# Weight maxima and two thirds of the weight quantization ahead of the scans, block scales multiplied behind the quantizers' transposes

**Trace summary.** The page is one execution under the profiler, slowest core; times in us unless marked ns, Lnnn a source line. Parts: engine busy times, 40 slices in busy tenths (PEclk is TensorE's granted clock), DMA queues, the critical chain, the costliest instruction groups (busy, mean ns, idle before and its releaser), DMA issues.

```text
span 89.6 us, 1774 instructions; the slowest of 8 cores (88.8 to 89.6 us)
## 1 busy us (share of the span) xinstructions
PE 76.1 (85%) x636; PEld 63.0 (70%) x636; DVE 64.9 (72%) x148; ACT 51.4 (57%) x115; POOL 52.5 (59%) x72
## 2 busy tenths in 40 slices
PE   2999999999989779394999997999799987992940
PEld 2998887656857567273789995977599974791730
DVE  2473479599993999694999999993379670799421
ACT  0922176858789459989999878777320223222320
POOL 6179990000999996999999999900014780113050
PEclk9999999999999999999999999999999999999999
DMA  1986000001554635000000000000000000000001
GB/s 28 179 235 181 3 0 0 7 7 48 176 91 162 217 93 162 4 0 0 4 7 0 0 0 0 0 0 0 7 0 0 0 0 7 0 4 0 0 1 57
DMA packets 3805, 3.76 MB, mean 42 GB/s; under 512 B 506, under 2 KB 2772, under 8 KB 3796
## 3 DMA queue, kind: packets, MB, share of 16 engines
q1 hardware_dynamic: 3236, 3.17, 12.7%
q10 hardware_dynamic: 560, 0.48, 2.7%
HBM read 3.50 MB, written 0.15 MB: 41 GB/s over the span
## 4 chain that ended last, share of the span: by engine, by line
PE 55%; DVE 19%; ACT 13%; issue 8%; POOL 2%; POOLq 1%; DVEq 0%; ACTq 0%
PE bank L507 29%; PE bank L591 7%; DVE hs L869 4%; ACT bank L424 4%; ACT hc L432 3%; PE bank L604 2%; PE bank L550 2%; PE bank L541 2%; ACT E L416 2%; PE bank L533 2%; PE bank L703 1%; DVE st L892 1%; DVE E L218 1%; PE bank L709 1%; PE bank L527 1%
## 5 line engine op out<-in xcount | busy, mean ns | idle before, releaser
L507 PE MATMUL bank<-ident 128*128 128x128 f32 x206 | 29.7, 296 | 5.2 <-ACT hc L432 3.5
L507 PEld LDWEIGHTS bank<-ident 128*128 128x128 f32 x206 | 25.6, 153 | 8.7 <-ACT hc L432 5.0
L869 DVE TENSOR_TENSOR_SCAN hs<-bank,h0T,dB 128x256 f32<-128x256 f32 x32 | 21.8, 732 | 0.6 <-ACT bank L424 0.5
L320 POOL TENSOR_TENSOR dB<-du,Bbc 128x512 f32<-128x512 f32 x16 | 20.2, 1273 | 0.0
L424 ACT ACTIVATE bank<-delta,negA 128x256 f32<-128x256 f32 x32 | 14.0, 478 | 4.3 <-DVE hs L869 4.3
L218 POOL TENSOR_TENSOR E<-E,duT 128x512 f32<-128x512 f32 x8 | 10.2, 1272 | 0.8 <-ACT E L416 0.7
L507 PE MATMUL bank<-ident,hs 128*128 128x128 f32 x64 | 9.8, 275 | 0.6 <-DVE hs L869 0.6
L416 ACT ACTIVATE E<-bank 128x512 f32<-128x512 f32 x16 | 9.0, 597 | 2.1 <-PE bank L591 2.1
L432 ACT ACTIVATE hc<-bank,Ct 128x256 f32<-128x256 f32 x21 | 8.8, 471 | 1.1 <-PE bank L507 1.1
L507 PE MATMUL bank<-ident,hc 128*128 128x128 f32 x64 | 9.3, 273 | 0.0
L591 PE MATMUL bank<-diagA,rest 64*128 64x256 f32 x64 | 8.7, 399 | 0.3 <-ACT E L416 0.3
(11 more groups left out here) (154 smaller groups left out, 115.3 us busy)
## 6 DMA issues: line engine op xcount, KB each, us to landing
Bbc<-b_rows SPq DMA_DIRECT2D x7, 256.0 KB, 3.5
head<-in_head ACTq DMA_DIRECT2D x1, 320.0 KB, 5.0
Bbc<-b_rows SPq DMA_DIRECT2D x2, 128.0 KB, 3.5
wraw<-in_w_down SPq DMA_DIRECT2D x1, 176.0 KB, 4.6
xs<-in_x SPq DMA_DIRECT2D x1, 128.0 KB, 2.5
xs<-in_x ACTq DMA_DIRECT2D x1, 128.0 KB, 3.3
wraw<-in_w_gate SPq DMA_DIRECT2D x1, 128.0 KB, 4.2
wraw<-in_w_up SPq DMA_DIRECT2D x1, 128.0 KB, 3.9
```

The lines of the kernel that those rows point to most:

```text
L320: nc.gpsimd.tensor_tensor(dB[:, state % HR], du1[:, :, :], row, ALU.mult).then_inc(S["dB_ready"], 1)
L507: return nc.tensor.matmul(out, src, ident[0:m, 0:m], start=start, stop=stop, is_transpose=True)
L869: nc.vector.tensor_tensor_scan(hs[:, state % HSR, dt], bank[DECAY[state % 2]][:, dt * W:(dt + 1) * W], dB[:, state % HR, dt], h0T[:, q, dt ...
```

**Timings so far.**

| | us |
|---|---|
| median of 3 runs (lowest, highest) | 92.94 (91.24, 93.06) |
| profiled execution | 91.42 |
| its span, slowest core (all cores 88.8 to 89.6) | 89.6 |
| busy: TensorE, VectorE, ScalarE, GpSimd | 76.1, 64.9, 51.4, 52.5 |
| VectorE busy in 46 to 52 and 52 to 58 us | 5.93, 5.96 |
| share of the chain that ended last: TensorE, VectorE, ScalarE, GpSimd | 55%, 19%, 13%, 2% |
| granted TensorE clock of that core | 1.000 |

**Reference program.**

```python
def fp4_quant_dequant(x):                      # blocks of 16 along the last dim
    xb = x.reshape(shape[:-1] + (shape[-1] // 16, 16))
    scale = maximum(max(abs(xb), axis=-1, keepdims=True) / 6.0, 1e-12)
    xn = xb / scale
    idx = searchsorted(_MID, abs(xn))          # nearest of 0 .5 1 1.5 2 3 4 6
    return (_GRID[idx] * sign(xn) * scale).reshape(shape)

def fp4_linear(x, w):
    return einsum('bsk,nk->bsn', fp4_quant_dequant(x), fp4_quant_dequant(w))

def ffn(x):                                    # x (4, 512, 128), w_gate/w_up (352, 128), w_down (128, 352)
    h = silu(fp4_linear(x, w_gate)) * fp4_linear(x, w_up)
    return fp4_linear(h, w_down)

x = x + layernorm(mamba_block(layernorm(x)))   # 256 channels, 16 states, scan over the sequence
x = x + layernorm(ffn(layernorm(x)))
```

**Modification.**

- The weights' maxima and reciprocals move to the start: gate and up (768 elements) before VectorE's hT additions, down (352) between them and the convolution taps. The load of w_down has a semaphore of its own. GpSimd multiplies by the reciprocals right after diagA.
- The lifts of gate and up go to an SBUF tile before the scans, and so do their rounding passes; GpSimd multiplies them by the scales once du1 is there, ahead of its first dB. Only part 2 (down) stays between scans.
- The matmuls of the row srb move from steps 15 and 14 to 12 and 14, and at step 16 the accumulation of state 13 comes before the transposes of state 15.
- Quantizers of the tail: the rounded values are transposed without their scales. GpSimd writes the scales spread over their blocks, TensorE transposes them too, ScalarE copies them to SBUF, and VectorE multiplies them in as it reads the transposed values from PSUM. The dummy strings are cut anew, from 70 and 32 to 56, 12, 4, 14, 14.

```diff
-WARM = {"hfqT": 70, "hqT": 32}
+WARM = (56, 12, 4, 14, 14)
...
 @@ GpSimd, start
+            for part in range(3):
+                pool.wait_ge(S["wx_scaled"], 1 if part < 2 else 2)
+                nc.gpsimd.tensor_tensor(blocks(wraw[:, PART[part]]), blocks(wraw[:, PART[part]]), spread(recip_w[:, PBLK[part]]),
+                                        ALU.mult).then_inc(S["wx_ready"], 1)
...
-            pool.wait_ge(S["wx_scaled"], 1)
-            for s in range(3):
-                nc.gpsimd.tensor_tensor(blocks(wraw[:, PART[s]]), blocks(wraw[:, PART[s]]), spread(recip_w[:, PBLK[s]]),
-                                        ALU.mult).then_inc(S["wx_ready"], 1)
+            pool.wait_ge(S["du1_ready"], 1)
+            requantized(0)
+            requantized(1)
...
-                if s in (6, 8, 10):
...
+                if s == 10:
+                    requantized(2)
...
-                nc.gpsimd.tensor_scalar(sc[:, j], amax[:, j], rs345[:, j, 1, 0:1], LEAST, ALU.mult,
+                nc.gpsimd.tensor_scalar(blocks(sc[:, j]), spread(amax[:, j]), rs345[:, j, 1, 0:1], LEAST, ALU.mult,
                                         ALU.max).then_inc(S["sc_ready"], 1)
...
-                nc.gpsimd.tensor_scalar(sc2[:, j], amax2[:, j], 1.0 / 6.0, LEAST, ALU.mult, ALU.max).then_inc(S["sc2_ready"], 1)
-            pool.wait_ge(S["low2_ready"], 1)
-            pool.wait_ge(S["sc2_ready"], 1)
-            nc.gpsimd.tensor_tensor(blocks(hht[:, 0]), blocks(hht[:, 0]), spread(sc2[:, 0]), ALU.mult).then_inc(S["hq_ready"], 1)
+                nc.gpsimd.tensor_scalar(blocks(sc2[:, j]), spread(amax2[:, j]), 1.0 / 6.0, LEAST, ALU.mult, ALU.max).then_inc(S["sc2_ready"], 1)
 @@ ScalarE
+            def lifted(part):
+                act.wait_ge(S["wx_ready"], part + 1)
+                nc.scalar.activation(lifts[:, PART[part]], wraw[:, PART[part]], ACT.Abs, scale=MAGIC).then_inc(S["wM_ready"], 1)
...
+            lifted(0)
             convolved(0, 0)
             convolved(0, 1)
             act.wait_ge(S["z_ready"], 1)
             nc.scalar.activation(flat(zs), bank[BANK["z"]][:, :], ACT.Silu).then_inc(S["zs_ready"], 1)
+            lifted(1)
...
-                if s in (2, 4, 8):
...
+                if s == 8:
...
-            act.wait_ge(S["hfqT_ready"], 1)
-            nc.scalar.activation(flat(hfT), bank[BANK["hfqT"]][:, 0:C * DM], ACT.Copy).then_inc(S["hfT_ready"], 1)
+            act.wait_ge(S["scT_ready"], 1)
+            nc.scalar.activation(scT[:, :], bank[BANK["scT"]][:, 0:C * DM], ACT.Copy).then_inc(S["scT_read"], 1)
...
             for j in range(C):
                 act.wait_ge(S["xn2_ready"], j + 1)
                 nc.scalar.activation(bank[BANK["g", j]][:, 0:F], hhx[:, j], ACT.Abs, scale=MAGIC).then_inc(S["hhM_ready"], 1)
-            for j in range(C):
-                act.wait_ge(S["hqT_ready"], j + 1)
-                nc.scalar.activation(flat(hqT[:, j, 0:NF - 1]), bank[BANK["hqT", j]][:, 0:(NF - 1) * P],
-                                     ACT.Copy).then_inc(S["hqT_act"], 1)
+                act.wait_ge(S["sc2T_ready"], j + 1)
+                f, m = FT[-1]
+                nc.scalar.activation(flat(sc2T[:, j, 0:NF - 1]), bank[BANK["sc2T", j]][:, 0:f], ACT.Copy)
+                nc.scalar.activation(sc2T[0:m, j, NF - 1], bank[BANK["sc2T", j]][0:m, f:f + P],
+                                     ACT.Copy).then_inc(S["sc2T_read"], 1)
 @@ TensorE
             for s in range(1, NS + 3):
+                ahead = s >= 3 and s == NS
+                if ahead:
+                    gathered(s - 3)
                 if s <= NS:
+                    turned_strip(s - 1)
+                if s >= 3 and not ahead:
+                    gathered(s - 3)
...
-                if s in (14, 15):
-                    j = 15 - s
+                if s in (12, 14):
+                    j = (12, 14).index(s)
...
-            warm(Y, WARM["hfqT"])
+            warm(Y, WARM[0])
+            pe.wait_ge(S["sc_ready"], C)
+            for j in range(C):
+                last = transposed(bank[BANK["scT"]][:, tile(j)], sc[:, j])
+            last.then_inc(S["scT_ready"], 1)
+            warm(Y, WARM[1])
             pe.wait_ge(S["wT_read"], 4)
             turned_input()
...
-            warm(Y, WARM["hqT"])
-            for j in range(C):
-                pe.wait_ge(S["hq_ready" if j == 0 else "hq1_ready"], 1)
+            warm(Y, WARM[2])
+            pe.wait_ge(S["scT_read"], 1)
+            turned_scales(0)
+            warm(Y, WARM[3])
+            turned_scales(1)
+            warm(Y, WARM[4])
+            pe.wait_ge(S["sc2T_read"], C)
+            for j in range(C):
+                pe.wait_ge(S["low2_ready"], j + 1)
...
 @@ VectorE
+            dve.wait_ge(S["w_in"], 16 * 4)
+            dve.wait_ge(S["rest_zeroed"], 1)
+            early = slice(0, PBLK[1].stop)
+            link(nc.vector.tensor_reduce(amax_w[:, early], blocks(wraw[:, 0:PART[1].stop]), AX.X, ALU.max,
+                                         apply_absolute_value=True))
+            link(nc.vector.tensor_scalar(recip_w[:, early], amax_w[:, early], NUDGE / 6.0, LEAST * NUDGE, ALU.mult, ALU.max))
+            nc.vector.reciprocal(recip_w[:, early], recip_w[:, early]).then_inc(S["wx_scaled"], 1)
             dve.wait_ge(S["sq_ready"], 1)
...
+            dve.wait_ge(S["wd_in"], 16)
+            late = PBLK[2]
...
             older_taps(0)
             older_taps(1)
...
+            dve.wait_ge(S["wM_ready"], 1)
+            raised(0, lifts[:, PART[0]])
+            lowered(0, lifts[:, PART[0]])
             dve.wait_ge(S["bt_ready"], 1)
...
-            nc.vector.tensor_tensor(blocks(flat(ht)), blocks(flat(ht)), both, ALU.mult).then_inc(S["hfq_ready"], 1)
+            dve.wait_ge(S["hfqT_ready"], 1)
+            dve.wait_ge(S["scT_read"], 1)
+            for j in range(C):
+                nc.vector.tensor_tensor(hfT[:, j], bank[BANK["hfqT"]][:, tile(j)], scT[:, tile(j)],
+                                        ALU.mult).then_inc(S["hfT_ready"], 1)
...
-            nc.vector.tensor_tensor(blocks(hht[:, 1]), blocks(hht[:, 1]), spread(sc2[:, 1]), ALU.mult).then_inc(S["hq1_ready"], 1)
             f, m = FT[-1]
             for j in range(C):
+                dve.wait_ge(S["sc2T_read"], j + 1)
+                dve.wait_ge(S["hqT_ready"], j + 1)
+                nc.vector.tensor_tensor(flat(hqT[:, j, 0:NF - 1]), bank[BANK["hqT", j]][:, 0:(NF - 1) * P],
+                                        flat(sc2T[:, j, 0:NF - 1]), ALU.mult).then_inc(S["hq_ready"], 1)
```

More of the change, by code:

```diff
@@ L111, in program @@
         wt = sb("wt", [P, WW])
+        lifts = sb("lifts", [P, 2 * NF * DM])
         amax_w, recip_w, sc_w = sb("amax_w", [P, WB]), sb("recip_w", [P, WB]), sb("sc_w", [P, WB])
@@ L147, in program @@
         z1, x1, zc, hx = (sb(n, [P, C, DM]) for n in ("z1", "x1", "zc", "hx"))
-        hlift, ht, hfT = (sb(n, [P, C, DM]) for n in ("hlift", "ht", "hfT"))
+        ht, hfT = (sb(n, [P, C, DM]) for n in ("ht", "hfT"))
         gth, hh, hhx, hht = (sb(n, [P, C, F]) for n in ("gth", "hh", "hhx", "hht"))
         hhlift = gth
-        hqT = sb("hqT", [P, C, NF, P])
+        hqT, sc2T = sb("hqT", [P, C, NF, P]), sb("sc2T", [P, C, NF, P])
+        scT = sb("scT", [P, C * DM])
         squares, out = sb("squares", [P, C, DM + 1]), sb("out_sb", [P, C, DM])
@@ L156, in program @@
         shift = sb("shift", [P, C])
-        amax, recip, sc = sb("amax", [P, C, LB]), sb("recip", [P, C, LB]), sb("sc", [P, C, LB])
-        amax2, recip2, sc2 = sb("amax2", [P, C, HB]), sb("recip2", [P, C, HB]), sb("sc2", [P, C, HB])
-        names = ("cols_in head_in mix_in outw_in row_in dtw_in w_in out_done const_ready times_ready centre_ready epsr_ready ones_row rest_zeroed mask_zeroed "
+        amax, recip, sc = sb("amax", [P, C, LB]), sb("recip", [P, C, LB]), sb("sc", [P, C, DM])
+        amax2, recip2, sc2 = sb("amax2", [P, C, HB]), sb("recip2", [P, C, HB]), sb("sc2", [P, C, F])
+        names = ("cols_in head_in mix_in outw_in row_in dtw_in w_in wd_in out_done const_ready times_ready centre_ready epsr_ready ones_row rest_zeroed mask_zeroed "
                  "a_exp a_ready mask_ready diagA_ready diag_ready link_v link_g mv1 rs1 rs1_kept hn_ready hnT_ready "
@@ L166, in program @@
                  "dA_ready dB_ready scan_done hT2_ready hc_act hc_vec hc_used "
-                 "wx_scaled wx_ready wM_ready wr_ready wq_ready wT_ready wT_read "
+                 "wx_scaled wx_ready wM_ready wh_ready wr_ready wq_ready wT_ready wT_read "
                  "yg_ready oT_ready oTe_ready oc_ready outsr_ready ot_ready y2s_ready y3_ready r_ready "
                  "mv3 rs3 z1_ready x1_ready mv4 rs4 zc_ready am_ready rc_ready recip_ready xn_ready hfM_ready lift_ready "
-                 "low_ready sc_ready hfq_ready hfqT_ready hfT_ready g_ready th_ready up_ready ud_ready "
-                 "hq1_ready am2_ready recip2_ready xn2_ready hhM_ready lift2_ready low2_ready sc2_ready hq_ready hqT_ready "
```

(153 more changed lines are left out.)

7 lines of the change are left out of this document (removed), and 4 rows, old and new, of the table BANK.

**After the run.** The kernel now needs 1.8% more time.

| | before | after |
|---|---|---|
| median, us (lowest, highest) | 92.34 (91.24, 93.06) | 93.52 (93.32, 93.72) |
| ratio of the times after to before | | 1.0185, 95% interval 1.0125 to 1.0244 |
| profiled execution, us | 91.42 | 93.72 |
| its slowest span, us (all cores) | 89.6 (88.8 to 89.6) | 91.9 (88.9 to 91.9) |
| first hT addition, us | 9.78 | 12.63 |

(The median of before has one more run in it than the one ahead of the prediction.) The kernel became 1.9% slower by the ratio. Medians and ranges are of all executions of a kernel, ratios only of those in the faster of the two states in which they ran. The first scan starts 3.76 us later on the slowest core, the stretch of the scans is 1.47 us shorter (34.02 us before, 32.55 after), and the tail is as long as it was.

What follows compares the result with a forecast made beforehand. The prediction took the kernel as a chain of many small steps, touched in three stretches. Its terms, 0.8 + 0.5 + 0.3 + 0.5 - 0.2 = 1.9 us and somewhat more, led to 90.6 us, range 88.8 to 92.2 us.

Steps and rivals of the forecast that it cites:

- the early maxima of the weights: Start, VectorE: early maxima, about 1.6 us, fit the 2.17 us hole before the first hT addition.
- the start would be 0.2 us later: Start: the weights must have landed before VectorE reaches their maxima; 0.2 us of delay allowed.
- Late weights, with slower quantizers: Weights land late, start steps slip 1.5 us, fillers cost quantizers 1 us more: 94 us; slower by over 2%: 0.07.
- two lifts on ScalarE and their rounding passes: Scans: lifts of parts 0 and 1, 0.41 us each, leave the chain of waits; gain 0.8 us.
- The reason given for keeping the gain: Scans: from scan 6 on VectorE is nearly always busy, so an earlier start there is kept.
- moving the matmuls of the row srb and the accumulation of state 13: Before the last transposes: srb's matmuls, 0.62 us, and state 13's accumulating transposes move ahead of the last scan; gain 0.5 us.
- the two quantizers of the tail: Tail: scale multiplications of 0.47 and 0.78 us leave the path; 0.3 and 0.5 us gained of 1.25 us removed.
- The mechanism: Tail: spread scales come late, then transposes wait on fixed fillers, 12 lasting 1.4 us and 14 lasting 1.6 us.

**Why the prediction was wrong.**

The prediction was 90.6 us, with 88.8 to 92.2 us as its range; the kernel took 93.52 us against 92.34. Its terms sum to a gain of 1.9 us, which from the 92.94 us known at the time gives 91.0 us; the other 0.4 us stand in no term.

The main cause: a scaling of 48 elements on VectorE, source and destination in SBUF, did not get done while GpSimd worked on its 2,048-element diagA product, and the change put it there. It took 2.47 us instead of 0.2 and held back hT, the input of TensorE's projections, which everything after it needs. With that scaling, its source and the reciprocal's source (and the same steps of the down weights) put into PSUM, the kernel took 90.12 us, 0.979 of the kernel before; with one such scaling added to the kernel before it took 95.5 us against 92.61, the scaling lasting as long as diagA, 3.62 or 3.63 us, on every core. The Trainium skill, page "SBUF — State Buffer", section "SBUF: two separate sides", describes the port pair shared by VectorE and GpSimd as an exclusive lock held for a whole instruction, the other one fully blocked; the trace agrees, with an end 0.04 to 0.05 us behind diagA on all eight cores. The Trainium skill, page "VectorE: DVE Perf Modes", section "What auto-detection actually checks", puts a single source and a destination that are both in SBUF among the conditions for the mode that takes both ports; the scalings with a source in PSUM, at 0.22 and 0.17 us beside GpSimd's products, agree.

Step by step:

- That the early maxima of the weights, about 1.6 us of work, fit the hole of 2.17 us before the first hT addition: this is the step that failed. With the small operands in PSUM the three operations took 0.96, 0.22 and 0.46 us, 1.64 in all, so the sum of durations was sound. But they had been read where GpSimd stood idle, and a duration of VectorE was taken as its own property. GpSimd's row for the same stretch (diagA from 7.48 to 11.10 us) was in the trace and was not laid beside the hole. The hole was also read on one core, the one with the largest: on the others it was 0.84 to 1.91 us. Even without the obstacle hT began at 10.54 us instead of 9.78 (slowest cores), yet the first scan started at 29.34 us, as before.
- That the start would be 0.2 us later, for weights that land late: the first scan came 3.76 us later. Two parts are measured. The late hT left TensorE idle for 2.4 us, the granted clock then fell to half on five cores, and the projections took 3.69 us instead of 1.91 on the slowest; with 22 more dummy transposes in that gap the kernel took 92.03 us, so 1.5 us of the time were the clock's. The blocked scalings themselves were the other 1.9 us (92.03 to 90.12 us, with the small operands in PSUM). The second small scaling (22 elements) ended with a GpSimd product as well, 0.59 us instead of 0.19. Late weights, with slower quantizers, were the prediction's way to 94 us, which is near the result by number only: with the small operands in PSUM the reduction waited 0.43 us for them on the slowest core, and up to 1.50 us on another, and the first scan was no later than in the kernel before.
- That two lifts on ScalarE and their rounding passes, once out of the scans, are worth 0.8 us: 0.83 us came, since scan 15 followed scan 0 after 29.35 us instead of 30.18. The two lifts of 0.41 us were in the chain as forecast, and TensorE's work behind the second began 0.82 us earlier. The reason given for keeping the gain, a VectorE that is nearly always busy from scan 6 on, did not hold: scan 6 came 1.79 us earlier and scan 8 only 0.82, after VectorE had waited for ScalarE (1.18 us) and TensorE (0.55 us). So the removal of 2.2 us from VectorE left nothing beyond the 0.82 us of the lifts.
- That moving the matmuls of the row srb and the accumulation of state 13 is worth 0.5 us: 0.64 us, from scan 15 to the first yg product.
- That the two quantizers of the tail gain 0.3 and 0.5 us: nothing; from the first yg product to the end of the span it took 26.2 us before and after. The mechanism was the one named (GpSimd's spread scales come late, and fixed dummy strings follow them), but its price was set too low: GpSimd took 0.76 us for 128 elements and 1.39 us for 352, against 0.33 and 0.32 us for the 8 and 22 unspread ones. Without the two strings that follow the scales' transposes the same stretch took 24.8 us on the slowest core, so they hid 1.4 us.

By the spans: 3.76 us lost at the start, 0.83 and 0.64 us won in the scans and behind them, 0 in the tail, gives 2.3 us, the difference of 91.9 and 89.6. The medians differ by 1.2 us only. No term of the prediction allowed for the lower granted clock in the tail of the kernel before: it showed on two cores of the profiled execution, where it took 27.0 and 27.2 us instead of 26.2, while the kernel after took 26.2 to 26.3 us there on all eight cores. That most executions of before lose their time there is likely but not shown, as they have no profile.

**What to carry to other kernels.**

Before moving a VectorE operation into a hole, look at what GpSimd does in that hole, and at the hole on every core: here scalings of 48 and 22 elements from SBUF to SBUF lasted until the GpSimd product beside them had ended, while those with a source in PSUM didn't. Such a block shows as a long duration, not as idle time, so scan for small shapes with large times, and compare their end with the other engine's. Count a delay of TensorE's input twice when it leaves TensorE idle (1.9 us for the wait and 1.5 for the clock here), and cut fixed dummy strings anew by the rows after a change: a string that once filled a wait becomes the wait.

**What was unexpected of the hardware.**

- The reduction over 768 SBUF elements ran beside diagA at 0.95 us, as fast as without it (0.94 us), and the additions and the reciprocal with a PSUM operand also ran beside it. In the tail, a reciprocal (22 elements, 0.29 us) and a product of two sources (352 elements, 0.53 us), all in SBUF, were as fast beside GpSimd's scaling of 1.40 us as elsewhere without it. Of these operations only the SBUF-to-SBUF scaling waited.
- Idle times of 2.25 to 2.44 us ahead of the projections were followed by the lower clock on five cores, while one core with 2.13 us kept the full clock. In the changed kernel without two of its dummy strings, seven cores were idle for 2.41 to 2.44 us; four lost the full clock and three kept it. In the run with the lone scaling, two cores that waited 2.04 us lost it and two others with the same 2.04 us didn't. So the length of the idle time alone did not decide it.
- GpSimd's scaling with a broadcast source costs by the elements it writes: 1.39 us for 352, against 0.32 us for 22.
